# Query, key and value projections of a pair of heads: half-height products placed in front of the full-height ones

## The diff under test

The four half-height products come first, and open the accumulation (`start=True`) in place of the full-height ones; the four full-height products follow and close it. The first half of the values is moved ahead of the key's product, and the semaphores that hand the banks to VectorE and ScalarE move to the last product of each bank.

```diff
-                mm(q, w["q_first"][:, cols], first, start=True, stop=False, skip_group_check=True)
-                mm(k, w["k_second"][:, cols], second, start=True, stop=False, skip_group_check=True)
-                mm(v0, first[:, c0], w["v_first"][:, cols], start=False, stop=False, skip_group_check=True)
-                mm(v1, second[:, c1], w["v_second"][:, cols], start=False, stop=False, skip_group_check=True)
-                mm(q, w["qk_rest"][upper, cols], second[upper], start=False, stop=True, skip_group_check=True)
-                mm(k, w["qk_rest"][lower, cols], first[lower], start=False, stop=True, skip_group_check=True)
-                mm(v0, second[upper, c0], w["v_rest"][upper, cols], start=False, stop=True,
-                   skip_group_check=True).then_inc(qv_psum, 1)
-                mm(v1, first[lower, c1], w["v_rest"][lower, cols], start=False, stop=True,
-                   skip_group_check=True).then_inc(kv_psum, 1)
+                mm(q, w["qk_rest"][upper, cols], second[upper], start=True, stop=False, skip_group_check=True)
+                mm(k, w["qk_rest"][lower, cols], first[lower], start=True, stop=False, skip_group_check=True)
+                mm(v0, second[upper, c0], w["v_rest"][upper, cols], start=False, stop=False, skip_group_check=True)
+                mm(v1, first[lower, c1], w["v_rest"][lower, cols], start=False, stop=False, skip_group_check=True)
+                mm(q, w["q_first"][:, cols], first, start=False, stop=True, skip_group_check=True)
+                mm(v0, first[:, c0], w["v_first"][:, cols], start=False, stop=True, skip_group_check=True).then_inc(qv_psum, 1)
+                mm(k, w["k_second"][:, cols], second, start=False, stop=True, skip_group_check=True)
+                mm(v1, second[:, c1], w["v_second"][:, cols], start=False, stop=True, skip_group_check=True).then_inc(kv_psum, 1)
```

## The program it belongs to

```python
qkv = (x @ qkv_w.T).reshape(b, n, 3, HEADS, HEAD_DIM).transpose(2, 0, 3, 1, 4)   # x: (64, 196, 192)
q, k, v = (qkv[0], qkv[1], qkv[2])
attn = jnp.einsum('bhqd,bhkd->bhqk', q, k) * scale
...
attn = jax.nn.softmax(attn, axis=-1)
out = jnp.einsum('bhqk,bhkd->bhqd', attn, v)
```

## Baseline

| what | value |
|---|---|
| median of three runs | 4324.06 us |
| the profiled execution's own time | 4321.5 us |
| its span, first to last instruction | 4319.7 us |
| PE (matrix products) busy | 4215.6 us, 98% |
| PEld (weight loads, overlapping PE) busy | 4014.3 us, 93% |
| DVE busy | 2305.5 us, 53% |
| ACT busy | 2107.0 us, 49% |
| POOL busy | 1149.3 us, 27% |
| mean granted TensorE clock | 0.988 of full speed |

### One profiled run, no edit

One profiled execution on the slowest core, in us unless ns is written; L12 is line 12 of the kernel. 1 busy time (PEld: TensorE's weight loads), 2 busy tenths in 40 slices (PEclk: granted clock), 3 DMA queues, 4 the chain that ended last, 5 costly groups with the idle time before them and its releaser, 6 DMA issues. The chain is left out here.

```text
span 4319.7 us, 88954 instructions
## 1 busy us (share of the span) xinstructions
PE 4215.6 (98%) x30940; PEld 4014.3 (93%) x30940; DVE 2305.5 (53%) x7006; ACT 2107.0 (49%) x6826; POOL 1149.3 (27%) x1562
## 2 busy tenths in 40 slices
PE   6969999999999999999999999999899999999999
PEld 6958999999999999999999999999899999999999
DVE  4125545655655665765664665566454444444444
ACT  0015655555555465566565555556244444444443
POOL 1002222232232232223223223223123223323322
PEclk9979999999999999999999999999899999999999
DMA  7732212112112012112112111112101111110110
GB/s 229 222 88 68 48 42 44 35 40 49 33 38 56 20 48 48 25 47 53 27 38 57 30 38 40 35 47 44 44 27 29 31 30 27 30 30 26 30 31 18
DMA packets 250112, 209.64 MB, mean 49 GB/s; under 512 B 58602, under 2 KB 235667, under 8 KB 249504
## 3 DMA queue, kind: packets, MB, share of 16 engines
q1 hardware_dynamic: 234110, 189.47, 18.3%
q10 hardware_dynamic: 14272, 9.64, 0.7%
q0 software_dynamic: 1312, 5.04, 0.4%
HBM read 135.53 MB, written 68.52 MB: 47 GB/s over the span
## 5 line engine op out<-in xcount | busy, mean ns | idle before, releaser
L1123 POOL TENSOR_TENSOR arena<-arena 98x392 f32<-98x392 f32 x768 | 646.0, 841 | 1959.1 <-DVE arena L1195 1959.1
L1028 ACT ACTIVATE arena<-banks,arena 98x196 f32<-98x196 f32 x1536 | 637.7, 420 | 642.5 <-DVE arena L1190 638.7
L897 PE MATMUL banks<-arena 96*98 96x196 f32 x3072 | 662.6, 338 | 1.8 <-DMA arena<-bias_rows 1.6
L928 PE MATMUL banks<-arena 98*96 98x196 f32 x3072 | 636.1, 330 | 0.9 <-DVE arena L1200 0.9
L1190 DVE TENSOR_REDUCE arena<-banks 98x2 f32<-98x392 f32 x768 | 425.5, 554 | 276.4 <-PE banks L897 274.4
L897 PEld LDWEIGHTS banks<-arena 96*98 96x98 f32 x3072 | 454.8, 164 | 50.2 <-issue 3.3
L928 PEld LDWEIGHTS banks<-arena 98*96 98x96 f32 x3072 | 440.8, 163 | 5.7 <-DVE arena L1200 1.4
L1200 DVE COPY arena<-banks 98x392 f32<-98x392 f32 x768 | 426.8, 556 | 2.3 <-PE banks L906 2.3
L906 PE MATMUL banks<-sb_ident,arena 98*98 98x98 f32 x3072 | 386.0, 247 | 4.3 <-POOL arena L1123 3.8
L1177 DVE COPY arena<-banks 64x196 f32<-64x196 f32 x384 | 135.5, 353 | 464.3 <-PE banks L885 463.7
L906 PEld LDWEIGHTS banks<-sb_ident,arena 98*98 98x98 f32 x3072 | 325.1, 127 | 37.1 <-POOL arena L1123 6.3
(11 more groups left out here) (254 smaller groups left out, 8961.7 us busy)
## 6 DMA issues: line engine op xcount, KB each, us to landing
arena<-in_xI SPq DMA_DIRECT2D x72, 384.0 KB, 4.5
bias_rows<-arena SPq DMA_DIRECT2D x32, 588.0 KB, 4.0
arena<-bias_rows SPq DMA_DIRECT2D x256, 73.5 KB, 2.6
sum_rows<-arena SPq DMA_DIRECT2D x256, 73.5 KB, 2.5
arena<-sum_rows SPq DMA_DIRECT2D x128, 147.0 KB, 2.5
arena<-h_attended SPq DMA_DIRECT2D x128, 147.0 KB
arena<-h_by_class SPq DMA_DIRECT2D x224, 72.0 KB
h_attended<-arena SPq DMA_DIRECT2D x64, 147.0 KB
```

Of the source, the lines that this page charges most:

```text
L897: t = mm(psum[0:TC, L0 + k % 2, c * NT:(c + 1) * NT], qx[0:KQ, h, c * TC:(c + 1) * TC], kx[0:KQ, h, :], start=True, stop=True)
L928: t = mm(psum[0:KQ, bank_of(pair_use(u)), (k % 2) * NT:(k % 2 + 1) * NT], vx[0:TC, kc, k % H1, :], pT[0:TC, k % 2, kc, :], start=(kc == 0) ...
L1028: e = nc.scalar.activation(prob[0:TC, k % 3, c, :], psum[0:TC, L0 + k % 2, c * NT:(c + 1) * NT], ACT.Exp, bias=nmax[0:TC, k % 3, c:c + 1], ...
L1123: tt(pr, pr, prec[0:TC, k % 3].rearrange("p (c o) -> p c o", o=1).broadcast_to([TC, 2, NT]), ALU.mult).then_inc(prob_ok, 1)
```

## Measured

New time over old: 1.0039, so close to no change.

The changed kernel takes 4339.15 us, the median of six runs (4336.41 to 4340.36), the kernel before 4321.91 us in six runs beside it: a ratio of 1.0039, 95% interval 1.0026 to 1.0052, or 17.2 us more (11 to 22). The profiled execution took 4336.41 us, its span is 4334.6 us. In the changed kernel lines 879 to 882 are the rests, 883 to 886 the query, first value, key and second value in full, and what stood at L897, L906, L928, L1012 and L1019 is now L895, L904, L926, L1010 and L1017.

The account below looks back on a forecast made before the run. The prediction took TensorE's own stream as the bound: 4324.1 us plus 10.4 us (27 ns more on the way out, times 384) gives about 4334.5 us, 8 in 10 between 4320 and 4342.

Parts of the forecast that it names:

- TensorE's stream bounds the stretch: Between 372 and 2990 us TensorE is busy for 2610.37 of 2618.00 us, and no other engine holds it up.
- The way into the rests keeps its price: From full to half height before the first query and key rests: a gap of 0.09 us, taken as unchanged.
- the rival's 35 us: First rest's weights load behind the longer weighing product, removing 0.09 us in 384 places; about 4300 us; over 0.2% faster: 0.17.
- The way out costs 27 ns more: From rests to full height: a 128-column load (191 ns) exposed instead of mostly a 98-column one (164 ns), 10.4 us over 384.
- A wait that TensorE does not have: Releasing the copies of Q and V a little earlier relieves no wait of TensorE, so it was given no gain.
- the drain that the prediction put ahead of the load: At both height crossings, about 0.09 and 0.10 us lost were read as a drain, then a weight load nothing hides.

## Review

### Why the prediction was right in direction and short in size

The main cause: moving the rests (the half-height products) to the front left the number of crossings between half and full height as it was, but put a longer weight load behind the crossing out of the rests, which nothing hides: 128 columns of the query's weights, 188 ns, where it was mostly the 98 columns of the logits, 164 ns. Distances here go from the modelled end of one pass on TensorE to that of the next, and the loop is the attention's, from the first to the last logits product; it went from 2683.6 to 2702.5 us in the two profiles. Around the pairs the distances sum to 13.6 us more, and 1.1 us of single waits, mostly for a DMA, come on top (832.2 to 846.8 us). The second cause is a wait for ScalarE that grew by about 5 us. The other steps of the loop took 0.9 us less, which makes the loop's 18.8 us; by the median times the change costs 17.2 us (11 to 22). With the values products first behind the rests, whose loads have 98 columns, the loss halved (ratio 1.0019 where it was 1.0039); with the keys and second values first, which hands ScalarE its bank sooner, it fell in another way (1.0016); with both it was gone (0.9999).

- **TensorE's stream bounds the stretch: right, but for waits that its busy share hides.** It is busy for 2605.85 of 2618.00 us after the change too, with 20059 passes started where it were 20197.
- **The way into the rests keeps its price: right.** The first rest's pass ends 359.9 ns behind a full pass before and 360.1 after, though the product ahead of it now streams for 166 ns a pass and not 109. That is the way by which the time was said to come out lower, a load hidden behind the longer stream; it did not happen in any of the 378 pairs that follow a weighing product (360 to 361 ns). The price itself was read too low, at 0.09 and 0.10 us for the two crossings: less the product's own pass it is 194 ns on the way in and 172 on the way out. The forecast used only the difference between two loads, so it did not suffer from this; the rival's 35 us did.
- **The way out costs 27 ns more: right, and counted too low.** In front of the logits the crossing went from 338 to 363 ns, and 3 ns more fall where a 128-column load stands behind the short pass of the first value: 28 ns, over 311 pairs 8.8 us. But 71 pairs were followed by something else, mostly by transposes, whose loads are shorter (127 and 141 ns, below) and which paid only 220 and 236 ns for the crossing. There the change adds 62 and 49 ns, and about 5 us over the 71 pairs. The prediction took the logits' load for all 384, 10.4 us where it measured 13.6.
- **"A wait that TensorE does not have": the step that failed.** The prediction read 2610.37 us busy of 2618.00 as no waiting. At 35 of the 98 places where a position bias follows the weighing product, its first pass came 445 ns behind in the kernel before, where 104 is usual: 12.0 us of waiting for ScalarE. The view of waits of TensorE's products has no row for it, since a pipelined product's record lasts on into the gap; that of its weight loads has, 35 waits of 15.1 us. With the change it is 580 ns at those 35 places, 4.7 us more. With keys and second values in front, ScalarE's bank is handed over earlier and the wait is gone at all 35, which shows that ScalarE's bank sets it. Why it grew by 135 ns the two traces show. From the product that signals ScalarE to the end of the weighing product ahead of the position bias, TensorE took 1839 ns before and 1668 after, because the way out, 172 ns over the logits' own pass, no longer lies in between. ScalarE needed nearly the same time for its copies: the position bias started 1941 ns behind the signalling product before and 1905 after. TensorE came 171 ns sooner, and was let go only 36 ns sooner.

The loads of the transposes, from the groups of the kernel before (count, busy us, mean ns, idle):

```profile
L766 PEld LDWEIGHTS banks<-sb_ident,arena 98*128 98x128 f32 x224 | 23.0, 141 | 4.8
L839 PEld LDWEIGHTS banks<-sb_ident,arena 96*98 96x98 f32 x224 | 21.3, 127 | 5.2
```

### What to carry to other kernels

Where products of different heights alternate, count the crossings, and price each by the load of the product that comes next; put a product with few weight columns there, and a crossing costs less without being moved (363 ns came down to 282 here). When a stage's order is changed on an engine that is full, look also at which bank is handed over last and who needs it: the distance between ends of consecutive passes shows waits that neither the busy share nor the waits of products have, and here the waits of the weight loads had them too. And a price that is the same at every place has to be checked against each of the things that can follow.

### What the runs showed of the hardware

A crossing between half and full height exposes the whole load of the next product and little else. The distance behind it, less the product's own pass, was 137 ns where the load's record has 127, 152 for 141, 172 for 164, 197 for 188, and on the way in 194 for 184 and 176 for 162: the load's duration and 8 to 14 ns, over six different followers; for the drain that the prediction put ahead of the load the trace leaves no more than that. Between products of 96, 98 and 128 rows there was no such price: the query's first full pass came 168 ns behind the 98-row weighing product, the 96-row logits 167 ns behind the 128-row output product, with 166 ns for their own pass. Even a 128-column load behind a pass of 109 ns cost 3 ns. Only behind passes of 8 columns a load showed there: the logits came 243 ns behind those of the position biases and of the values (42 places), 77 more than usual.

A load's duration went with the columns and hardly with the rows: 98 columns took 162 ns on 64 rows and 165 on 128, and 128 columns took 184 ns on 64 rows and 188 to 191 on 128. The Trainium skill, "TensorE: Matmul & The Clock Gate", section "LDWEIGHTS (loading the stationary operand)", says the same: columns count and the contraction does not, with a duration in ns of the columns over 1.2. For the 30 columns between the two that is an estimate of 25 ns by that page of the Trainium skill; the trace has 22 to 26. The durations themselves are longer than by that rule, and the loads of the transposes, with 127 and 141 ns for the same two widths, are only 14 ns apart.

The same page of the Trainium skill, in the section "The mechanism" of its part on packing, lists that loads run beside products in flight only where the row groups differ; further up in that section it names the background weight buffer as another way. Here loads of full height ran ahead behind full-height products on the same rows, as L884's, which started 0.17 us ahead, so the first sentence does not hold here without the second; which buffer took them no run shows. At a change between half and full height they did not run ahead.
